# Two graph-attention layers on eight cores: the first key products by contraction chunks, and the first transfers issued without holding

## The chip, the cores and the metric

The kernel runs on the eight cores of one Trainium2 chip, each core on sixteen graphs of its own; the cores exchange nothing. The metric is device time in microseconds (us) of the slowest core.

## The reference

Two layers, each an attention over the 128 nodes of a graph, masked by one adjacency matrix, followed by a residual sum and a layer norm. The input `x` is 128 graphs of 128 nodes by 512 features, in float32.

```python
def _L0_gnn_ref(x, adj, Wq, bq, Wk, bk, Wv, bv, Wo, bo):
    q = (x @ Wq + bq).reshape(b, n, H, HD)
    k = (x @ Wk + bk).reshape(b, n, H, HD)
    v = (x @ Wv + bv).reshape(b, n, H, HD)
    scores = jnp.einsum('bqhd,bkhd->bhqk', q, k) / jnp.sqrt(jnp.float32(HD))
    scores = scores + (1.0 - adj)[None, None, :, :] * -1000000000.0
    attn = jax.nn.softmax(scores, axis=-1)
    out = jnp.einsum('bhqk,bkhd->bqhd', attn, v).reshape(b, n, d)
    return out @ Wo + bo
...
x = _layernorm(x + _L0_gnn_ref(x, adj, ...), axis=-1)
x = _layernorm(x + _L1_gnn_ref(x, adj, ...), axis=-1)   # the same, without Wo
return x
```

## The kernel before

A core's sixteen graphs are four quads of four graphs (512 tokens, T). A step s takes one quad through one layer: steps 0 to 3 are layer 0, steps 4 to 7 layer 1. In a step TensorE (PE) makes the keys of the quad, then the queries, the values of the first graph, the scores, the attention of the quad of the step before, the remaining values and, in layer 0, the output projection of the quad before. Its order is written out by hand; every other engine follows through semaphores.

Every float32 product is made of three products in a faster format: each operand is split into a high part (a cast) and a low part (the operand minus its high part), and high x high, high x low and low x high are summed in PSUM. The contraction over 512 features is four chunks of 128. A key tile (128 of the 512 output features, all 512 tokens) is therefore 4 x 3 matmuls of 512 columns, the keys of a step 48 of them, the queries 48 more (`feature_unit`, L515 in the profile).

Step 0 has a start of its own, since nothing is in the chip yet:

- VectorE (DVE) zeroes a tile and PE runs 30 matmuls of 256 columns on it (L720) ahead of any data.
- SyncE's queue (SP) brings `x` of the first quad, one graph (256 KB) a transfer (L325), and `Wk` by column blocks: four transfers of 256 KB, each of which reads 512 byte pieces, since a block is 128 of 512 columns (`load_key_columns`, L297). ScalarE's (ACT) queue brings the first column block. SP holds transfers back: column block 1 waits until the first graph has landed, the fourth graph until block 0 has, blocks 2 and 3 until the second graph has, and the two halves of `Wq` (512 KB each, L321) until block 1 and the third graph have.
- The splits are shared: high parts of graphs 0 and 2 on DVE (L903), of graphs 1 and 3 on ACT (L735); low parts of graphs 0 and 2 on GpSimd (POOL, L1152), of graphs 1 and 3 on DVE (L890). High parts of the key weights are ACT's (L731), their low parts DVE's (L885). The same for `Wq` at L739 and L880.
- PE makes the first two key tiles in halves of two graphs (`first_unit`, L493, 256 columns a matmul): tiles 0 and 1 for the first pair of graphs, then for the second pair. Then it makes key tiles 2 and 3 and the four query tiles whole (L515).

Behind that SP brings the small tiles, `Wv`, `x` of the second quad, `Wo` and so on; those that wait on SP wait in the order written.

Of the kernel before, what the change touches and what calls it, by code (L numbers as in the profile page):

```python
# [26 lines left out]
P = 128  # L27
NODES = 128
D = 512
# [18 lines left out]
def adj_resnorm_kernel(nc, x_tok, x_feat, adj, wts, biases, out):  # L48
# [3 lines left out]
    with ExitStack() as ctx:  # L52
# [96 lines left out]
        x_hi_act = sem("x_hi_act")  # L149
        x_hi_set = sem("x_hi_set")  # L150
        x_lo_first = sem("x_lo_first")
# [44 lines left out]
        X_BEFORE = -2  # L196
# [14 lines left out]
        def columns(t, u):  # L211
            return t[:, :, P * u:P * (u + 1)]

        def key_landing(u):
            return landing[u // 2][:, u % 2 * NC * P:(u % 2 + 1) * NC * P].rearrange("p (c n) -> p c n", c=NC)
# [80 lines left out]
        def load_key_columns(eng, u):  # L296
            eng.dma_start(key_landing(u), columns(wts["k0"].rearrange("(c p) n -> p c n", p=P), u)).then_inc(k_in[u], 16)  # L297
# [21 lines left out]
        def _(sp):  # L319
# [4 lines left out]
            def load_first_x(b):  # L324
                sp.dma_start(x_raw[b][:], x_feat[0, b]).then_inc(raw_in[b], 16)  # L325
# [6 lines left out]
            def load_raw(s, b, layer):  # L332
                if layer == 0:
                    src = x_feat[s, b]
                else:
                    src = x1_feat[s - G, b].rearrange("p r k -> p (r k)")

                    sp.wait_ge(x1_feat_out[b % 2], 64 * (2 * (s - G) + b // 2 + 1))


                if s > 1:
                    sp.wait_ge(x_lo_set, X_BEFORE + QB * (s - 1) + b + 1)
                elif b % 2 == 0:
                    sp.wait_ge(x_lo_set, b // 2 + 1)
                else:
                    sp.wait_ge(x_lo_first, b // 2 + 1)
                sp.dma_start(raw_of(b)[:], src).then_inc(raw_in[b], 16)

            def load_res(a, b):
                if a == LAST:  # L350

                    sp.wait_ge(x_lo_set, X_BEFORE + QB * (LAST + 1))
# [132 lines left out]
        def _(pe):  # L485
            def first_unit(u, m):

                tok = slice(m * T // 2, (m + 1) * T // 2)
                cols = slice(u * P, u * P + P)

                def product(wp, xp, first, last):
                    for c in range(NC):
                        end = pe.matmul(ring[K_BANK[u]][:, tok], wp[:, c, cols], xp[:, c, tok],  # L493
                                        start=(first and c == 0), stop=(last and c == NC - 1))
                    return end

                pe.wait_ge(x_hi_set, m + 1)
                pe.wait_ge(x_hi_act, m + 1)
                pe.wait_ge(k_hi_set, u + 1)
                product(w_hi["k"], xt_hi[0], True, False)  # L500
                pe.wait_ge(x_lo_set, m + 1)
                pe.wait_ge(x_lo_first, m + 1)
                product(w_hi["k"], xt_lo[0], False, False)
                pe.wait_ge(k_lo_set, u + 1)
                end = product(w_lo["k"], xt_hi[0], False, True)
                if m == 1:
                    end.then_inc(k_done, 1)


# [91 lines left out]
            def step(s):  # L601
# [4 lines left out]
                if not first:  # L606
                    pe.wait_ge(x_hi_set, X_BEFORE + QB * s + QB)
                    pe.wait_ge(x_lo_set, X_BEFORE + QB * s + QB)
# [3 lines left out]
                for m in range(NC):  # L612

                    if m == 0:
                        need(pe, masked_set, 2 * QB * s)
                    else:
                        need(pe, v_set, QB * a + m + 1)
                    if first and m < 2:
                        first_unit(0, m)
                        first_unit(1, m)  # L620
                        continue
                    if first:
                        pe.wait_ge(k_hi_set, m + 1)
                        pe.wait_ge(k_lo_set, m + 1)
                    keys(s, m)
                if first or turn:
                    pe.wait_ge(w_hi_set, 2 if first else 10)
                    pe.wait_ge(w_lo_set, 2 if first else 10)
                for m in range(NC):
# [37 lines left out]
            def last_step():  # L667
                a = LAST - 1
                masked = 2 * QB * LAST
                pe.wait_ge(x_hi_set, X_BEFORE + QB * LAST + QB)  # L670
                pe.wait_ge(x_lo_set, X_BEFORE + QB * LAST + QB)
# [47 lines left out]
            for n in range(30):  # L719
# [8 lines left out]
        def _(act):  # L728
            def key_high(u):
                act.wait_ge(k_in[u], 16)  # L730
# [561 lines left out]
```

## Time and profile before

| | us |
|---|---|
| median of 3 runs (389.39 to 410.61) | 390.27 |
| the profiled execution | 389.89 |
| its span, first to last instruction, slowest core (core 6) | 387.7 |
| spans of the eight cores | 385.0 to 387.7 |
| PE busy in the span of core 6 | 378.9 |
| first matmul, first key matmul, first query matmul on core 6 | 1.17, 7.40, 20.93 |

How to read it: the time of an execution is the slowest core's span plus some 2.2 us that lie outside it. A share of the span by engine says little here; what matters is what PE does in the first 21 us, and whether everything behind moves with it.

### The profile page before, as it was taken

What the parts mean: (1) busy time and instruction counts of PE and PEld (TensorE: products, weight loads), DVE (VectorE), ACT (ScalarE), POOL (GpSimd) and SP (SyncE); (2) the same over time, 40 slices, a digit from 0 to 9 for tenths busy, and PEclk for the clock granted to TensorE, in tenths of its full rate; (3) what the DMA queues carried; (4) which work ended last, traced back from release to release, by engine and by line L of the source; (5) the groups of instructions that cost most, each with busy time, mean ns of one, the idle gap of its engine ahead of it and who ended that gap; (6) DMA issues with size and microseconds to landing.
All of it is one profiled execution on the core that took longest, in us unless ns stands there. A gap on an engine that the chain in (4) does not pass through costs nothing.

```text
span 387.7 us, 7589 instructions; the slowest of 8 cores (385.0 to 387.7 us)
## 1 busy us (share of the span) xinstructions
PE 378.9 (98%) x2498; PEld 321.2 (83%) x2498; DVE 253.3 (65%) x936; ACT 213.6 (55%) x699; POOL 175.5 (45%) x173
## 2 busy tenths in 40 slices
PE   8899999999999999999999999999999999999994
PEld 7788888888888888889888898888888888888784
DVE  2663931586932869608589867792399529749975
ACT  2655963594233971428964269233495339538642
POOL 1131458045755429626208627664057404513662
PEclk9999999999999999999999999999999999999999
DMA  6899954613567044679342675356617771674784
GB/s 157 244 294 241 213 167 109 167 31 80 138 188 219 3 108 101 159 188 310 82 141 68 167 187 170 87 151 164 207 42 168 212 233 27 148 188 150 182 228 169
DMA packets 55191, 60.94 MB, mean 157 GB/s; under 512 B 6464, under 2 KB 39488, under 8 KB 55104
## 3 DMA queue, kind: packets, MB, share of 16 engines
q1 hardware_dynamic: 51168, 58.62, 56.9%
q10 hardware_dynamic: 3984, 1.84, 2.0%
q8 instruction: 20, 0.33, 0.4%
q14 instruction: 19, 0.16, 0.2%
HBM read 27.93 MB, written 15.73 MB: 113 GB/s over the span
## 4 chain that ended last, share of the span: by engine, by line
PE 87%; DMA 4%; DVE 3%; POOL 2%; issue 2%; ACTq 1%; ACT 0%; POOLq 0%
PE ring L515 44%; PE ring L524 30%; PE ring L551 8%; PE ring L562 6%; POOL prob L1162 2%; DMA x_raw<-x_feat 1%; DMA prob<-w_k 1%; DMA att_lo<-bv_row 1%; ACTq L311 1%; DVE norm L991 1%; PE ring L493 1%; DVE prob L925 1%; DVE x_raw L985 1%; DVE xt_lo L890 0%; POOL x_res L1182 0%
## 5 line engine op out<-in xcount | busy, mean ns | idle before, releaser
L1162 POOL TENSOR_TENSOR prob<-prob,inv_sum 128x512 f32<-128x512 f32 x64 | 66.9, 1071 | 103.3 <-DVE inv_sum L933 103.3
L925 DVE CUSTOM_DVE_ANT_0 prob<-ring,mask 128x128 f32<-128x128 f32 x256 | 55.3, 285 | 82.5 <-PE ring L551 82.5
L770 ACT ACTIVATE prob<-prob,neg_max 128x128 f32<-128x128 f32 x256 | 99.3, 405 | 11.6 <-DVE neg_max L925 11.6
L750 ACT ACTIVATE k_full<-ring,bk_col 128x512 f32<-128x512 f32 x32 | 37.3, 1220 | 61.6 <-PE ring L515 61.6
L1152 POOL TENSOR_TENSOR xt_lo<-x_raw,xt_hi 128x512 fp32r<-128x512 f32 x30 | 41.7, 1410 | 27.8 <-DVE xt_hi L903 27.8
L770 ACT ACTIVATION_READ_ACCUMULATOR prob<-prob,neg_max 128x1 f32 x256 | 52.4, 205 | 0.0
L756 ACT ACTIVATE q_full<-ring,bq_col 128x512 f32<-128x512 f32 x32 | 22.0, 689 | 54.4 <-PE ring L515 54.4
L515 PE MATMUL ring<-xt_lo,w_hi_q 128*128 128x512 f32 x128 | 49.8, 389 | 0.0
L515 PE MATMUL ring<-xt_hi,w_hi_q 128*128 128x512 f32 x128 | 49.8, 389 | 0.0
L515 PE MATMUL ring<-xt_hi,w_lo_q 128*128 128x512 f32 x128 | 49.8, 389 | 0.0
L524 PE MATMUL ring<-w_hi_v,xt_hi 128*128 128x512 f32 x124 | 49.4, 398 | 0.0
L524 PE MATMUL ring<-w_hi_v,xt_lo 128*128 128x512 f32 x124 | 48.3, 390 | 0.0
L524 PE MATMUL ring<-w_lo_v,xt_hi 128*128 128x512 f32 x124 | 48.3, 390 | 0.0
L515 PE MATMUL ring<-xt_hi,w_hi_k 128*128 128x512 f32 x120 | 46.8, 390 | 0.0
L515 PE MATMUL ring<-xt_lo,w_hi_k 128*128 128x512 f32 x120 | 46.7, 389 | 0.0
L515 PE MATMUL ring<-xt_hi,w_lo_k 128*128 128x512 f32 x120 | 46.7, 389 | 0.0
L1170 POOL TENSOR_TENSOR norm<-norm,minus_half 128x1 f32<-128x1 f32 x32 | 18.6, 582 | 47.7 <-DVE norm L997 44.7
L903 DVE CAST xt_hi<-x_raw 128x512 fp32r<-128x512 f32 x30 | 25.6, 892 | 9.4 <-DMA x_raw<-x_feat 9.4
L551 PEld LDWEIGHTS ring<-k_full,q_full 64*128 64x128 f32 x512 | 29.2, 188 | 2.8 <-issue 2.8
L551 PE MATMUL ring<-k_full,q_full 64*128 64x128 f32 x512 | 30.7, 275 | 0.0
L1157 POOL TENSOR_TENSOR x_res<-x_res,bo_row 128x512 f32<-128x512 f32 x16 | 20.1, 1284 | 21.5 <-DMA x_res<-x_tok 21.5
L524 PEld LDWEIGHTS ring<-w_hi_v,xt_hi 128*128 128x128 f32 x124 | 23.3, 188 | 5.9 <-issue 1.2
(94 smaller groups left out, 696.6 us busy)
## 6 DMA issues: line engine op xcount, KB each, us to landing
x_raw<-x_feat SPq DMA_DIRECT2D x32, 256.0 KB, 6.1
prob_t<-prob SPq DMA_DIRECT2D x64, 128.0 KB, 2.7
prob_t<-prob_t SPq DMA_DIRECT2D x60, 128.0 KB, 2.7
x_res<-x_tok SPq DMA_DIRECT2D x28, 256.0 KB, 4.8
x_feat<-x_turned SPq DMA_DIRECT2D x64, 64.0 KB, 2.1
x_tok<-x_res SPq DMA_DIRECT2D x16, 256.0 KB, 2.4
out<-x_res SPq DMA_DIRECT2D x12, 256.0 KB, 3.0
att_lo<-x_turned SPq DMA_DIRECT2D x24, 64.0 KB, 2.1
```

Source lines behind the costliest of these rows:

```text
L515: last = pe.matmul(ring[bank][:], wp[:, c, cols], xp[:, c, :], start=(c == 0 and n == 0), stop=(c == NC - 1 and n == 2))
L524: last = pe.matmul(ring[bank][:], xp, wp[:, c, :], start=(c == 0 and n == 0), stop=(c == NC - 1 and n == 2))
L551: last = pe.matmul(ring[2 * b + e][:, c * NODES:(c + 1) * NODES], q_full[rows, c, tok], k_full[rows, c, tok], start=True, stop=True)
L562: last = pe.matmul(ring[att_bank(a, b)][e * HD:(e + 1) * HD, c * NODES:(c + 1) * NODES], v_of(a, b)[:, h * HD:(h + 1) * HD], by_head(prob_ ...
L750: act.activation(key_columns(m), key_bank_view(s, m), ACT.Identity, bias=bk_col[layer_of(s)][:, m:m + 1]).then_inc(k_set, 1)
L756: act.activation(q_full[:, m, :], ring[m][:], ACT.Identity, bias=bq_col[layer_of(s)][:, m:m + 1]).then_inc(q_set, 1)
L770: last = act.activation(prob[b][:, i, n, :], prob[b][:, i, n, :], ACT.Exp, bias=neg_max[b][:, i, n:n + 1], scale=-1.0, accum_out=row_sum[b ...
L903: dve.tensor_copy(features(xt_hi[s % 2], b), raw_view(raw)).then_inc(x_hi_set, 1)
L925: last = dve.tensor_tensor_reduce(prob[b][:, i, n, :], score_bank(b, i)[:, n, :], mask[layer][:], -SCALE, BIG, ALU.add, ALU.min, neg_max[b ...
L1152: pool.tensor_tensor(features(xt_lo[s % 2], b), raw_view(raw), features(xt_hi[s % 2], b).bitcast(F32), ALU.subtract).then_inc(x_lo_set, 1)
L1157: pool.tensor_tensor(x_res[b][:], x_res[b][:], bo_row[:], ALU.add).then_inc(x_res_set, 1)
L1162: pool.tensor_tensor(prob[b][:, i], prob[b][:, i], inv_sum[b][:, i, :].unsqueeze(2).to_broadcast([P, NC, NODES]), ALU.mult).then_inc(norm_ ...
```

## The change

Step 0 is cut along the contraction instead of along the output and the tokens. A second copy of the first quad, `x_first`, is laid out on the host as four chunks of 128 features by 512 tokens, and `Wk` is brought as four row blocks (128 rows of 2 KB), so that chunk c of both gives one matmul of each of the three products to each of the four key tiles. The four key tiles grow in turn in four PSUM banks, three matmuls a chunk each. The queries are made in two passes, one for each half of `Wq`. SP and ACT issue `x`, `Wk` and `Wq` with no wait between. DVE makes all four high parts of `x`, POOL all four low parts; ACT keeps the high and DVE the low parts of the weights. The matmuls on zeroes fall from 30 to 22. The counts of the semaphores for `x` change with it (`X_BEFORE` goes, `x_hi_act` and `x_lo_first` go).

```diff
-            load_first_x(0)
-            load_first_x(1)
-            sp.wait_ge(raw_in[0], 16)
-            load_key_columns(sp, 1)
-            load_first_x(2)
-            sp.wait_ge(k_in[0], 16)
-            load_first_x(3)
-            sp.wait_ge(raw_in[1], 16)
-            load_key_columns(sp, 2)
-            load_key_columns(sp, 3)
-            sp.wait_ge(k_in[1], 16)
-            load_weight("q0", 0, landing[2], w_in[2])
-            sp.wait_ge(raw_in[2], 16)
-            load_weight("q0", 1, landing[3], w_in[3])
-            sp.wait_ge(raw_in[3], 16)
+            for c in range(2):
+                load_first_x(c)
+            for c in range(2, NC):
+                load_first_x(c)
+                load_key_rows(sp, c)
+            for i in range(2):
+                load_weight("q0", i, landing[2 + i], w_in[2 + i])
             for tile, n in ((bk_col[0], "bk0"), (bq_col[0], "bq0")):
                 sp.dma_start(tile[:], biases[n + "_col"]).then_inc(cols_in, 16)
-            sp.wait_ge(k_in[3], 16)
+            sp.wait_ge(raw_in[3], 16)
...
+            def first_keys():
+                def product(m, c, wp, xp, first=False, last=False):
+                    return pe.matmul(ring[K_BANK[m]][:], wp[:, c, m * P:(m + 1) * P], xp[:, c, :],
+                                     start=first, stop=last)
+                for c in range(NC - 1):
+                    pe.wait_ge(x_hi_set, c + 1)
+                    pe.wait_ge(k_hi_set, c + 1)
+                    for m in range(NC):
+                        product(m, c, w_hi["k"], xt_hi[0], first=(c == 0))
+                    pe.wait_ge(x_lo_set, c + 1)
+                    for m in range(NC):
+                        product(m, c, w_hi["k"], xt_lo[0])
+                    pe.wait_ge(k_lo_set, c + 1)
+                    for m in range(NC):
+                        product(m, c, w_lo["k"], xt_hi[0])
+                c = NC - 1
...
+                for m in range(NC):
+                    product(m, c, w_hi["k"], xt_hi[0])
+                    product(m, c, w_hi["k"], xt_lo[0])
+                    product(m, c, w_lo["k"], xt_hi[0], last=True).then_inc(k_done, 1)
...
+            def first_queries():
+                for i in range(2):
+                    pe.wait_ge(w_hi_set, i + 1)
+                    pe.wait_ge(w_lo_set, i + 1)
+                    for m in range(NC):
...
-            for n in range(30):
+            for n in range(22):
                 last = pe.matmul(ring[0][:, 0:2 * P], idle[:, 0:P], idle, start=True, stop=True)
...
-            load_key_columns(act, 0)
-            key_high(0)
-            first_x_high(1)
-            key_high(1)
-            first_x_high(3)
-            key_high(2)
-            key_high(3)
+            load_key_rows(act, 0)
+            load_key_rows(act, 1)
+            for c in range(NC):
+                key_high(c)
...
-            x_high(0, 0, x_raw[0])
-            key_low(0)
-            first_x_low(1)
-            x_high(0, 2, x_raw[2])
-            key_low(1)
-            first_x_low(3)
-            key_low(2)
-            key_low(3)
+            for c in range(NC):
+                first_x_high(c)
+                key_low(c)
...
-            x_low(0, 0, x_raw[0])
-            x_low(0, 2, x_raw[2])
+            for c in range(NC):
+                first_x_low(c)
```

## Rows read from the trace of the kernel before

**Rows 1.** Page, busy time of each engine, share of the span, instructions.

```profile
PE 378.9 (98%) x2498; PEld 321.2 (83%) x2498; DVE 253.3 (65%) x936; ACT 213.6 (55%) x699; POOL 175.5 (45%) x173
```

**Rows 2.** Chain that ended last, core 6: start us, us, what.

```profile
0.73 4.67 DMA prob<-w_k
...
5.42 5.33 DMA x_raw<-x_feat
...
12.99 2.63 PE ring L493 x20
15.62 16.35 PE ring L515 x72
...
46.85 13.37 PE ring L515 x59
```

**Rows 3.** The same chain on core 2.

```profile
13.31 16.35 PE ring L515 x72
```

**Rows 4.** Spans of the cores and their mean granted TensorE clock.

```profile
core 2: 385.1 us, clock 0.995
...
core 6: 387.7 us, clock 0.998
```

**Rows 5.** PE in order of time, core 6: start us, us, instructions, [idle before, releaser].

```profile
1.17 6.39 PE L720 MATMUL ring<-xt_lo 128*128 128x256 f32 x30 [1.17 <-DVE xt_lo L1130]
...
5.18 1.05 PE L720 MATMUL ring<-xt_lo 128*128 128x256 f32 x4
...
6.67 0.89 PE L720 MATMUL ring<-xt_lo 128*128 128x256 f32 x5
...
7.40 0.64 PE L493 MATMUL ring<-xt_hi,w_hi_k 128*128 128x256 f32 x4
...
10.24 0.71 PE L493 MATMUL ring<-xt_hi,w_hi_k 128*128 128x256 f32 x4 [1.24 <-ACT w_hi_k L731]
...
12.99 0.71 PE L493 MATMUL ring<-xt_lo,w_hi_k 128*128 128x256 f32 x4 [0.58 <-DVE xt_lo L890]
...
20.93 0.39 PE L515 MATMUL ring<-xt_hi,w_hi_q 128*128 128x512 f32 x1
```

**Rows 6.** Windows of core 6; the last two columns are DMA share and GB/s.

```profile
2.00:4.00 2.00, 2.00 (x11) 2.00 (x11) 0.13 (x1) 0.51 (x1) 0.00 (x0) 1.00 0.83 221
4.00:6.00 2.00, 2.00 (x11) 2.00 (x11) 0.30 (x1) 0.57 (x1) 1.28 (x1) 1.00 0.86 217
6.00:8.00 2.00, 2.00 (x15) 2.00 (x14) 1.39 (x2) 0.69 (x2) 0.00 (x0) 1.00 0.80 122
...
22.00:32.00 10.00, 10.00 (x45) 8.29 (x45) 5.99 (x6) 4.98 (x6) 5.45 (x4) 1.00 1.06 304
```

**Rows 7.** ACT, DVE and POOL in order of time, core 6, columns as in 5.

```profile
5.43 0.63 ACT L731 ACTIVATE w_hi_k<-prob 128x512 fp32r<-128x512 f32 x1 [2.92 <-DMA prob<-w_k]
6.21 0.63 ACT L735 ACTIVATE xt_hi<-x_raw 128x512 fp32r<-128x512 f32 x1 [0.15 <-DMA x_raw<-x_feat]
...
3.87 0.43 DVE L903 CAST xt_hi<-x_raw 128x512 fp32r<-128x512 f32 x1 [2.75 <-DMA x_raw<-x_feat]
...
11.44 1.41 DVE L890 TENSOR_TENSOR xt_lo<-x_raw,xt_hi 128x512 fp32r<-128x512 f32 x1 [0.29 <-ACT xt_hi L735]
...
15.87 2.58 DVE L880 TENSOR_TENSOR w_lo_q<-prob,w_hi_q 128x1024 fp32r<-128x1024 f32 x2 [1.51 <-ACT w_hi_q L739]
...
23.79 1.23 DVE L880 TENSOR_TENSOR w_lo_v<-prob_t,w_hi_v 128x1024 fp32r<-128x1024 f32 x1 [0.51 <-ACT w_hi_v L739]
...
4.45 1.28 POOL L1152 TENSOR_TENSOR xt_lo<-x_raw,xt_hi 128x512 fp32r<-128x512 f32 x1 [3.63 <-DVE xt_hi L903]
10.62 1.67 POOL L1152 TENSOR_TENSOR xt_lo<-x_raw,xt_hi 128x512 fp32r<-128x512 f32 x1 [4.89 <-DVE xt_hi L903]
25.50 5.45 POOL L1152 TENSOR_TENSOR xt_lo<-x_raw,xt_hi 128x512 fp32r<-128x512 f32 x4 [13.20 <-DVE xt_hi L903]
```

**Rows 8.** Tile x_raw, first 36 us: duration ns min/median/max, starts.

```profile
L903 DVE CAST xt_hi<-x_raw x6: 421/426/1519, 3.9 to 27.0; 128x512 fp32r<-128x512 f32 x6
```

More of the change, by code:

```diff
@@ L45, with adj_resnorm_kernel @@
 assert HD * 2 == P and NC * 2 == H and QB * NODES == 512
-def adj_resnorm_kernel(nc, x_tok, x_feat, adj, wts, biases, out):
+def adj_resnorm_kernel(nc, x_tok, x_feat, x_first, adj, wts, biases, out):
     G = x_feat.shape[0]
@@ L193, in adj_resnorm_kernel @@
         y_out = [sem(f"y_out{b}") for b in range(QB)]
-        X_BEFORE = -2
         LAST = 2 * G - 1
@@ L209, in half, with key_landing @@
             return t[:, 2 * h:2 * h + 2, :].rearrange("p c n -> p (c n)")
[L211 to L215, printed above, removed]
+        def key_landing(c):
+            return landing[c // 2][:, c % 2 * D:(c % 2 + 1) * D]
         def features(t, b):
@@ L485, in _ @@
         def _(pe):
[L486 to L507, printed above, removed]
+            def first_keys():
[14 more added lines that the diff above has]
+                c = NC - 1
+                pe.wait_ge(x_hi_set, NC)
+                pe.wait_ge(k_hi_set, NC)
+                pe.wait_ge(x_lo_set, NC)
+                pe.wait_ge(k_lo_set, NC)
+                for m in range(NC):
+                    product(m, c, w_hi["k"], xt_hi[0])
+                    product(m, c, w_hi["k"], xt_lo[0])
+                    product(m, c, w_lo["k"], xt_hi[0], last=True).then_inc(k_done, 1)
@@ new lines, in first_queries @@
+            def first_queries():
[3 more added lines that the diff above has]
+                    for m in range(NC):
+                        cols = slice(m * P, (m + 1) * P)
+                        for c in range(2 * i, 2 * i + 2):
+                            parts = [(w_hi["q"], xt_hi[0]), (w_hi["q"], xt_lo[0]), (w_lo["q"], xt_hi[0])]
+                            for n, (wp, xp) in enumerate(parts):
+                                last = pe.matmul(ring[m][:], wp[:, c, cols], xp[:, c, :],
+                                                 start=(c == 0 and n == 0), stop=(c == NC - 1 and n == 2))
+                        if i == 1:
+                            last.then_inc(q_done, 1)
@@ L611, in step @@
                     pe.wait_ge(w_lo_set, 8)
-                for m in range(NC):
+                if first:
+                    first_keys()
+                    first_queries()
+                for m in range(0 if first else NC):
                     if m == 0:
-                        need(pe, masked_set, 2 * QB * s)
+                        pe.wait_ge(masked_set, 2 * QB * s)
                     else:
[L617 to L624, printed above, removed]
+                        pe.wait_ge(v_set, QB * a + m + 1)
                     keys(s, m)
[L626 to L629, printed above, removed]
+                if turn:
+                    pe.wait_ge(w_hi_set, 10)
+                    pe.wait_ge(w_lo_set, 10)
+                for m in range(0 if first else NC):
                     if layer_of(s - 2) == 0:
@@ L728, in _, with key_high @@
         def _(act):
-            def key_high(u):
-                act.wait_ge(k_in[u], 16)
-                act.activation(columns(w_hi["k"], u), key_landing(u), ACT.Copy).then_inc(k_hi_set, 1)
-            def first_x_high(b):
-                act.wait_ge(raw_in[b], 16)
-                act.activation(features(xt_hi[0], b), raw_view(x_raw[b]), ACT.Copy).then_inc(x_hi_act, 1)
+            def key_high(c):
+                act.wait_ge(k_in[c], 16)
+                act.activation(w_hi["k"][:, c, :], key_landing(c), ACT.Copy).then_inc(k_hi_set, 1)
             def first_high(i):
@@ L1252, in build_program @@
     out = nc.dram_tensor("out", (quads, QB, NODES, D), F32, kind="ExternalOutput").ap()
-    adj_resnorm_kernel(nc, aps["x_tok"], aps["x_feat"], aps["adj"], {s: aps[f"w_{s}"] for s in FIRST + SECOND},
+    adj_resnorm_kernel(nc, aps["x_tok"], aps["x_feat"], aps["x_first"], aps["adj"], {s: aps[f"w_{s}"] for s in FIRST + SECOND},
                        {n.replace("b_", "b"): ap for n, ap in aps.items() if n.startswith("b_")}, out)
@@ L1269 @@
               .reshape(CORES, quads, QB, P, D))
+    x_first = (x_feat[:, 0].reshape(CORES, QB, P, BLK, NC, SQ).transpose(0, 4, 2, 1, 3, 5)
+               .reshape(CORES, NC, P, T))
     shared = {
@@ L1284 @@
         shared[f"b_{short}_col"] = np.ascontiguousarray(bias.reshape(NC, P).T)
-    per_core = [{"x_tok": np.ascontiguousarray(x_core[c]), "x_feat": np.ascontiguousarray(x_feat[c]), **shared}
+    per_core = [{"x_tok": np.ascontiguousarray(x_core[c]), "x_feat": np.ascontiguousarray(x_feat[c]),
+                 "x_first": np.ascontiguousarray(x_first[c]), **shared}
                 for c in range(CORES)]
```

46 lines of the change are left out of this document (21 added, 25 removed).

## Prediction

> **What bounds the kernel now.** I began with the page's busy times: PE is busy 98% of the span [rows 1], but that is an average, so the question for a change in step 0 is whether the rest of the run moves when step 0 moves. The chain that ended last answers it. On core 6 it runs through two transfers (the first column block of `Wk` from 0.73, then graph 3 of `x` from 5.42), and from 12.99 on it is PE alone [rows 2]; it leaves PE only at the very end, after the last scores. The reader is to see that the two DMA pieces lie in the first 11 us and that nothing interrupts PE behind them. The second witness is the comparison of cores. Core 2 reaches the same point of the program, its 72 whole key and query matmuls, at 13.31, core 6 at 15.62, 2.31 later [rows 2, 3], and their spans differ by 2.6 [rows 4]. So a delay of step 0 goes into the span at one for one, and a gain should come out of it the same way. That is the main premise.
>
> Then PE's own order of time on the slowest core [rows 5]. Matmuls on zeroes run from 1.17, the first key matmul starts at 7.40, there are waits of 1.24 us (for the high part of column block 1) and 0.58 us (for the low part of graph 3), and the first query matmul starts at 20.93. From 7.40 to 20.93 are 13.53 us. The 72 matmuls of 512 columns take 16.35 us [rows 2], 0.227 each, so 48 key matmuls of that size are 10.90. The excess of 2.63 is what waiting costs, with a little for the matmuls of 256 columns.
>
> **The change part by part.** *Fewer matmuls on zeroes.* They run 0.213 apart: from the one at 5.18 to the one at 6.67 are 7 steps, 1.49 us [rows 5]. That is 256 columns at 1.2 GHz, the lower of TensorE's two levels, though the granted clock of these windows reads 1.00 [rows 6]. The last ones before 7.40 come faster: from 6.67, five take 0.73, where five at 0.213 would take 1.07, so the rise to 2.4 GHz lies near 6.95. From 5.18 to 6.67 are eight places, and four more follow up to 7.40, so 5.18 is the 19th of the thirty and the 23rd is at 5.18 + 4 x 0.213 = 6.03. The key matmuls can start there, 1.37 us earlier than now. Up to 6.95 they run at half pace, which gives back (6.95 - 6.03) / 2 = 0.46.
>
> *Key matmuls in chunks.* The number of columns is the same, 48 x 0.227 = 10.90 at the higher level. The weights change with every matmul before and after, and the loads hide behind the matmuls (PEld 83% [rows 1]), so cycling through four banks is costed at 0; if that cover failed the nearest row, a matmul after a wait, adds 0.07 for a group of four (0.71 against 0.64 [rows 5]), under 1 us for all twelve groups. I take 0.1 for the boundaries of chunks.
>
> *Transfers.* The first chunk needs `x_first` 0 (SP) and rows 0 of `Wk` (ACT), 0.52 MB in flight together. Core 6 moved 221 GB/s from 2 to 4 us and 217 from 4 to 6, and 304 over 22 to 32, when much was queued [rows 6]. With 221 from 2.0 on, the pairs land at 4.4 and 6.7; then SP alone carries x 2, k 2, x 3, k 3 to 7.9, 9.1, 10.3 and 11.5, and the halves of `Wq` to 13.9 and 16.2. The upper end, 304, gives 8.9 for k 3. I take 221, as it was measured in the same start. That transfers of one queue land in order is read from graphs 0 and 1, issued one behind the other: cast starts at 3.87 and 6.21 [rows 7].
>
> *Splits.* ACT takes 0.63 for a high part of the weights, DVE 0.43 for a high part of x, POOL 1.28 to 1.67 for a low part [rows 7]; DVE takes 0.69 for a low part of the weights in quiet and 1.41 for the same form beside POOL [rows 7]. Chunk 0: weights cast by 5.0, x by 4.8, x low by 6.5 at the latest, weights low by 6.4. PE starts at 6.03 with high x high, which needs only the casts, and keeps busy at half pace until the others are there. Chunk 0 ends at 6.03 + 0.46 + 2.72 = 9.2; chunk 1 is needed then and was split by 8.8 (x low last, 6.7 + 0.43 + 1.67). Chunk 2, needed at 11.9, landed by 9.1. Chunk 3, needed at 14.65, landed at 11.5 and is split by 12.8. So the cover is 0.4 us at chunk 1 and 1.8 at chunk 3. The break-even for chunk 3 is a landing at 13.3, that is 2.1 MB in 11.3 us, 186 GB/s.
>
> *Queries.* The first half of `Wq` lands at 13.9, is cast and subtracted by 16.2 (half of the 2.58 for two [rows 7]); PE wants it at 17.4. The second half is wanted 5.4 later. Two passes cost nothing, since the number of matmuls is the same.
>
> *Queues that the steps are moved past.* SP now issues ten transfers without a wait, and its first wait, for x 3, is at 10.3 instead of 3.87. The masks and small columns are behind it as before. `Wv` still waits for the first half of `Wq`, which comes at 13.9, not 14.78; the low part of `Wv` was set at 25.0 [rows 7] for PE's use at 32.0 [rows 2], 7 us of cover against the 3.5 that PE gains. x of the second quad was split by 30.95 [rows 7] for a use at 46.85 [rows 2]: 16 us of cover. ACT's two issues stand before its table load and end well before the first landing.
>
> *Sum on core 6.* Queries start at 6.03 + 0.46 + 10.90 + 0.1 = 17.5 instead of 20.93: 3.4 to 3.5 us less. Span 387.7 - 3.45 = 384.25. The profiled execution took 389.89, 2.19 more than its span: 386.4. It lies 0.4 below the median of 390.27, which keeps one run well above the two others; 386.5 is my forecast for a median.
>
> A rule of the Trainium skill speaks against the new sharing of the splits: the page SBUF — State Buffer, section Who interferes with whom, says that DVE and GpSimd have one pair of SBUF ports in common as an exclusive lock, which DVE's two-input operations contend for when GpSimd reads SBUF. The trace agrees as far as DVE's 0.69 turned into 1.41 beside POOL [rows 7]. What that would do here is the first rival.
>
> **The rivals.** *DVE and POOL set the pace.* All four low parts of x are POOL's now, and DVE has eight operations beside them. DVE's worst rows are 1.52 for a cast [rows 8] and 1.41 for a subtraction, 2.93 a chunk, more than PE's 2.72. From 4.4 four chunks end at 16.1, not before 14.65: 1.5 more, 388.0. Against it: POOL is busy half the time, so not every operation of DVE meets it, and 0.43 + 0.69 + 1.28 one after another is still 2.4.
>
> *The landings set the pace.* Between 186 and 141 GB/s part of the gain goes; the mean of 2 to 8 us was 187 [rows 6], but that stretch held transfers back and read 512 byte pieces. At 160, k 3 lands at 15.1 and is split by 16.4: 388.2.
>
> *The landings make it slower.* At 141 GB/s k 3 lands at 16.9, chunk 3 starts at 18.2, and queries start where they do now. At 122, the rate of 6 to 8 us with a share of 0.80 [rows 6], k 3 lands at 19.2 and queries start at 23.2: 2.3 slower, 392.2. It would need the all-at-once queue of the two cores to slow each other throughout; 304 over ten full microseconds speaks against it.
>
> *The clock rises late.* Thirty matmuls without a pause stood before the rise. If PE waits at 6.03, for instance since rows 0 of `Wk` land only at 5.4 as now, the key matmuls run at half pace for longer: each microsecond costs 0.5. A rise at 10 gives 388.0; all 48 keys at 0.427 would end at 26.5, 395.4. For it: eight matmuls fewer. Against it: only a wait of a few tenths is in sight, and after the rise waits of 1.24 and 0.58 us did not bring the lower pace back (0.71 for four [rows 5]).
> The Trainium skill, TensorE: Matmul & The Clock Gate, What's actually happening, has the half rate as the resting state that sustained activity ends. The trace agrees: slow at first, fast near 6.95.
>
> *The gain is hidden further on.* If a step behind is late by itself, the time stays at 390. Core 2 shows that 2.3 of the 3.5 pass through; 7 and 16 us of cover speak for the rest.
>
> **How the numbers follow.** Forecast 386.5, chance 0.62, its own range 385.3 to 387.5: the lower end from a start at 304 GB/s and an earlier rise on the core that ends last. DVE and POOL 0.13, 388.0; landings between 141 and 186, 0.09, 388.2; below, slower than now, 0.03, 392.2; a late rise 0.06, 388 to 395; hidden 0.07, 390. From 384.9 (0.4 for the scatter of runs below 385.3) to 388.9, the first three cases with the bounds of their costs and part of the late rise are held, and some 0.15 is left out. A change of under 2%, 7.8 us, can hardly be told from none in this kernel. Faster by that would need queries at 13.1, which 10.9 us of key matmuls after a first landing at 3.87 do not allow: 0.01. Slower by 2%, 398, is beyond even the worst clock case: 0.02. The rest, 0.97, is within it.
>
> **What would show it.** First key matmul near 6.0; no idle time of PE over 0.2 us from there; first query matmul near 17.5 on every core, so that the spans lie closer together; k 3 landed before 13.3; spans about 366.7 longer than the start of queries. Wrong would be: an idle PE before a chunk, with POOL or DVE named as releaser (first rival) or a DMA (second and third); 0.427 between key matmuls past 8 us; a new wait of PE in step 1.

## The result, and the profile after

The changed kernel takes 409.69 us (median of seven executions, 409.44 to 411.8), the kernel before 389.82 (seven, 389.08 to 410.61, two of them above 410). The ratio is 1.0521, 95% interval 1.0483 to 1.0559: slower by 5%, where 386.5 was forecast. The profiled execution took 409.44.

The first view to read is the list of the cores, the one of [rows 4]: span and mean granted TensorE clock.

```profile
core 0: 406.9 us, clock 0.919
core 1: 407.2 us, clock 0.921
core 2: 407.2 us, clock 0.923
core 3: 406.3 us, clock 0.920
core 4: 384.4 us, clock 0.998
core 5: 383.6 us, clock 0.996
core 6: 406.9 us, clock 0.925
core 7: 405.4 us, clock 0.921
```

There are two kinds of cores. Cores 4 and 5 take 384.4 and 383.6, and 384.25 was forecast. The six others take 22 us more, and their clock is lower. They come in pairs: 0 and 1, 2 and 3, 6 and 7 share the low clock, 4 and 5 do without it. The page of core 1, one of the two longest, says when ([rows 1] have the busy times of such a page before); the digits are the granted clock in 40 slices of 10.2 us, and before all forty of them are 9:

```profile
PE 399.4 (98%) x2466; PEld 337.7 (83%) x2466; DVE 254.3 (62%) x936; ACT 212.6 (52%) x697; POOL 178.5 (44%) x175
...
PEclk9888888888888888899999999999999999999998
```

PE is busy for 20.5 us longer than on the slowest core before, with 32 instructions less, so it isn't waiting: each matmul takes longer. Windows of core 0, then of core 4, with the columns of [rows 6] (the clock is the third number from the end), give the edges:

```profile
10.00:11.00 1.00, 1.00 (x7) 0.81 (x6) 1.00 (x2) 0.00 (x0) 1.00 (x1) 1.00 1.02 379
11.00:12.00 1.00, 1.00 (x6) 0.83 (x5) 0.81 (x1) 0.63 (x1) 0.64 (x2) 0.92 1.02 389
12.00:13.00 1.00, 1.00 (x6) 0.82 (x5) 0.96 (x1) 0.32 (x2) 1.00 (x1) 0.81 0.99 249
...
140.00:160.00 20.00, 20.00 (x131) 17.14 (x130) 13.35 (x74) 16.54 (x77) 6.30 (x7) 0.81 0.24 55
160.00:180.00 20.00, 20.00 (x80) 16.63 (x79) 17.25 (x30) 4.28 (x4) 14.20 (x14) 0.86 0.45 115
180.00:200.00 20.00, 20.00 (x183) 17.39 (x184) 5.83 (x55) 8.76 (x31) 6.69 (x6) 1.00 0.85 246
```

```profile
12.00:13.00 1.00, 1.00 (x6) 0.83 (x5) 1.00 (x1) 0.64 (x1) 0.86 (x1) 1.00 0.68 220
...
140.00:160.00 20.00, 20.00 (x90) 16.57 (x89) 17.26 (x30) 5.01 (x5) 14.64 (x14) 1.00 0.54 134
```

On core 0 the clock falls from 1.00 (2.4 GHz) to 0.81 between 11 and 12 us, in the middle of the key matmuls, and comes back near 175. On cores 2 and 3 the fall is near 11, on 6 and 7 near 13.5. What this does to single matmuls is in PE's order of time, core 0 first, then core 4 (columns of [rows 5]):

```profile
6.03 1.46 PE L471 MATMUL ring<-xt_hi,w_hi_k 128*128 128x512 f32 x4
...
10.07 1.07 PE L471 MATMUL ring<-xt_lo,w_hi_k 128*128 128x512 f32 x4
...
11.93 1.22 PE L471 MATMUL ring<-xt_hi,w_hi_k 128*128 128x512 f32 x4
...
15.35 0.43 PE L471 MATMUL ring<-xt_lo,w_hi_k 128*128 128x512 f32 x1
15.61 0.43 PE L471 MATMUL ring<-xt_hi,w_lo_k 128*128 128x512 f32 x1
...
18.24 0.43 PE L505 MATMUL ring<-xt_hi,w_hi_q 128*128 128x512 f32 x1
```

```profile
6.32 1.56 PE L471 MATMUL ring<-xt_hi,w_hi_k 128*128 128x512 f32 x4
7.71 1.09 PE L471 MATMUL ring<-xt_lo,w_hi_k 128*128 128x512 f32 x4
...
15.70 0.39 PE L471 MATMUL ring<-xt_hi,w_lo_k 128*128 128x512 f32 x1
15.93 0.39 PE L471 MATMUL ring<-xt_hi,w_hi_k 128*128 128x512 f32 x1
...
17.97 0.39 PE L505 MATMUL ring<-xt_hi,w_hi_q 128*128 128x512 f32 x1
```

Matmuls of 512 columns start 0.262 us apart on core 0 from 11.9 on, 0.227 apart on core 4. Over some 164 us (11.6 to 175.4) that costs 164 x (1 - 0.227 / 0.262) = 22 us, and the spans differ by 22.5. The fall of the clock is nearly the whole of the difference.

In executions above 420 us, of either kernel, four cores of one half of the chip run low for part or all of the time; they are left out of all counts below.

### The profile page after: what moved, and what is told of

Its sections match the earlier page's. It is cut to its first block, busy times and chain, and to the rows that moved or that the text cites. A ratio compares the mean times of both kernels' runs of the same rounds, so it can differ in the third digit from the quotient of the medians.

```text
span 407.2 us, 7521 instructions; the slowest of 8 cores (383.6 to 407.2 us)
## 1 busy us (share of the span) xinstructions
PE 399.4 (98%) x2466; PEld 337.7 (83%) x2466; DVE 254.3 (62%) x936; ACT 212.6 (52%) x697; POOL 178.5 (44%) x175
## 4 chain that ended last, share of the span: by engine, by line
PE 90%; POOL 3%; DVE 3%; issue 2%; DMA 1%; POOLq 0%; ACT 0%
PE ring L515 39%; PE ring L524 31%; PE ring L551 8%; PE ring L562 6%; PE ring L505 3%; PE ring L471 3%; POOL prob L1150 2%; DMA prob<-w_k 1%; POOL x_res L1170 1%; DVE norm L979 1%; DVE prob L913 1%; DVE x_raw L973 1%; POOL norm L1158 0%; DVE norm L983 0%; DVE x_res L968 0%
## 5 line engine op out<-in xcount | busy, mean ns | idle before, releaser
L524 PE MATMUL ring<-w_hi_v,xt_hi 128*128 128x512 f32 x124 | 51.5, 415 | 0.0
L524 PE MATMUL ring<-w_hi_v,xt_lo 128*128 128x512 f32 x124 | 50.4, 407 | 0.0
L524 PE MATMUL ring<-w_lo_v,xt_hi 128*128 128x512 f32 x124 | 50.4, 406 | 0.0
L1135 POOL TENSOR_TENSOR xt_lo<-x_raw,xt_hi 128x512 fp32r<-128x512 f32 x28 | 38.7, 1400 | 15.3 <-DVE xt_hi L891 15.3
L515 PE MATMUL ring<-xt_hi,w_lo_q 128*128 128x512 f32 x112 | 45.0, 402 | 0.0
L515 PE MATMUL ring<-xt_lo,w_hi_q 128*128 128x512 f32 x112 | 45.0, 402 | 0.0
L515 PE MATMUL ring<-xt_hi,w_hi_q 128*128 128x512 f32 x112 | 45.0, 402 | 0.0
L551 PEld LDWEIGHTS ring<-k_full,q_full 64*128 64x128 f32 x512 | 31.3, 200 | 3.0 <-issue 3.0
L551 PE MATMUL ring<-k_full,q_full 64*128 64x128 f32 x512 | 32.9, 287 | 0.0
L524 PEld LDWEIGHTS ring<-w_hi_v,xt_lo 128*128 128x128 f32 x124 | 24.7, 200 | 5.2
```

Source lines behind the costliest of these rows:

```text
L515: last = pe.matmul(ring[bank][:], wp[:, c, cols], xp[:, c, :], start=(c == 0 and n == 0), stop=(c == NC - 1 and n == 2))
L524: last = pe.matmul(ring[bank][:], xp, wp[:, c, :], start=(c == 0 and n == 0), stop=(c == NC - 1 and n == 2))
L551: last = pe.matmul(ring[2 * b + e][:, c * NODES:(c + 1) * NODES], q_full[rows, c, tok], k_full[rows, c, tok], start=True, stop=True)
L1135: pool.tensor_tensor(features(xt_lo[s % 2], b), raw_view(raw), features(xt_hi[s % 2], b).bitcast(F32), ALU.subtract).then_inc(x_lo_set, 1)
```

## Experiments

Each chip answers differently, so a kernel is compared only with others of the same chip (which chip the first measurement ran on isn't on record). The measure is how many of the four pairs of cores lose their clock in an execution (mean under 0.97). The kernel before does so too: 410.61 and 410.57, two of its seven times in the first measurement, are what one or two such pairs make of it, judging by 410.5 to 411.7 in the five executions on the third chip in which one or two of its pairs fell. "First key" is the start of the first key matmul on the eight cores of the profiled execution.

| kernel | first key, us | pairs fallen | time: median, us | ratio (95%), undisturbed executions unless marked |
|---|---|---|---|---|
| change, first measurement | 5.45-7.02 | 24 of 28 | 409.69 | 1.0521 (1.0483-1.0559), fallen |
| **first chip:** before | 6.57-7.47 (earlier profile) | 0 of 68 | 389.88 | |
| e1, 30 zero matmuls | 6.10-7.16 | 13 of 24 | 409.27 | all fallen |
| e2, transfers held | 5.39-6.74 | 5 of 16 | 409.49 | one of four not fallen: 388.12 |
| e3, before, transfers not held | 6.13-8.67 | 0 of 40 | 389.2 | 0.9998 (0.9982-1.0014) |
| e4, before, 44 zero matmuls | 7.81-8.78 | 0 of 40 | 390.3 | 1.0014 (0.9999-1.0028) |
| **second chip:** before | | 0 of 116 | 390.65 | |
| e5, 44 zero matmuls | 7.86-9.11 | 0 of 40 | 389.5 | 0.9971 (0.9952-0.999) |
| e6, halves of 256 columns | 5.30-7.23 | 0 of 40 | 388.75 | 0.9953 (0.9933-0.9973) |
| e7, tile by tile | 6.47-8.81 | 1 of 36 | 390.83 | 1.0007 (0.9991-1.0023) |
| e8, low parts shared | 5.25-6.84 | 0 of 36 | 389.01 | 0.9967 (0.9937-0.9997) |
| **third chip:** before | | 0 of 32 | 389.5 | |
| e9, change | 5.28-7.05 | 15 of 20 | 409.38 | 1.051 (1.0495-1.0526), fallen |
| e10, halves of 256 | 5.22-7.22 | 11 of 16 | 410.33 | all fallen |
| e11, tile by tile | 6.55-7.86 | 5 of 24 | 400.56 | 1.0042 (1.0026-1.0058) |
| e12, low parts shared | 5.20-6.56 | 18 of 24 | 409.69 | 1.0526 (1.0497-1.0555), fallen |
| **fourth chip:** before | | 0 of 100 | 390.49 | |
| e13, change | 5.79-7.58 | 0 of 20 | 389.39 | 0.9943 (0.9919-0.9967) |
| e14, 44 zero matmuls | 7.88-9.21 | 1 of 36 | 389.63 | 0.997 (0.9949-0.9991) |
| e15, before, 22 zero matmuls | 5.78-7.45 | 0 of 36 | 391.29 | 1.0014 (0.9991-1.0037) |
| e16, change's order, all waits | 6.50-8.50 | 4 of 40 | 391.18 | 1.0005 (0.9992-1.0019) |
| **third chip again:** before | | 6 of 64 | 391.11 | |
| e17, change | 5.26-6.83 | 20 of 24 | 409.39 | 1.0509 (1.0466-1.0552), fallen |
| e18, 44 zero matmuls | 7.90-9.16 | 11 of 48 | 410.68 | 0.9988 (0.996-1.0016) |

**Which part of the change does it? The first chip.** e1 puts the eight zero matmuls back:

```diff
-            for n in range(22):
+            for n in range(30):
```

> The changed kernel with 30 matmuls on zeroes again instead of 22; nothing else. In the changed kernel most cores show a granted clock of 0.81 from about 11 to 14 us on until about 174 us, and cores 4 and 5, where it stayed at 1.00, span 384. Theory 'unbroken entry': the clock is lowered where the key matmuls on real data start at the full pace and run on without a break. Here they start near 7.4 and still run unbroken: most cores at 0.81 again, 409 to 412 us. Rival 'shorter warm-up': with 22 the rise to the full pace meets real data, with 30 zeroes. Then the cores stay near 1.00 and the time is 386 to 388 us.

All six executions fell, 13 pairs of 24. So the eight zero matmuls that were taken out aren't what is missing. (The change itself wasn't run on this chip, so whether 13 of 24 here, or 5 of 16 below, is fewer than its share stays open.) In the list of cores of its profile the pairs without a fall have the spans that the change has:

```profile
core 0: 406.4 us, clock 0.924
...
core 2: 384.8 us, clock 0.995
```

e2 holds the transfers back behind earlier landings as before, but moves the same chunks:

```diff
             load_first_x(0)
             load_first_x(1)
+            sp.wait_ge(raw_in[0], 16)
+            load_key_rows(sp, 1)
             load_first_x(2)
+            sp.wait_ge(k_in[0], 16)
             load_first_x(3)
+            sp.wait_ge(raw_in[1], 16)
...
```

> The changed kernel with the transfers held back in the order and with the waits of the kernel before, row blocks in place of column blocks, only block 0 on ScalarE's queue; matmuls, splits and the 22 matmuls on zeroes as in the change. Theory 'unbroken entry': PE now waits between chunks (some tenths to 1.5 us each), so the granted clock stays at 1.00 on most cores and the time is 387 to 391 us. Rival 'transfers': full transfers beside the matmuls bring the clock down; with holding, also 387 to 391. Rival 'form' (four banks by chunks, 512 columns) and rival 'shorter warm-up': still 0.81 on most cores, 409 to 412 us.

Three of four fell. e3 is the opposite edit on the kernel before, all six holds out:

```diff
             load_first_x(0)
             load_first_x(1)
-            sp.wait_ge(raw_in[0], 16)
             load_key_columns(sp, 1)
             load_first_x(2)
-            sp.wait_ge(k_in[0], 16)
             load_first_x(3)
-            sp.wait_ge(raw_in[1], 16)
...
```

> The kernel before with one edit: all transfers of x, Wk by column blocks, and Wq issued on SyncE's queue with no wait between. Theory 'unbroken entry': the key matmuls of the first two tiles still wait for graph 1 to 3 and for column block 1, but less; clock at 1.00 on some cores and 0.81 on others, 386 to 411 us. Rival 'transfers': most cores at 0.81, 409 to 412 us. Rivals 'form' and 'shorter warm-up': 1.00 as before, 387 to 390 us.

None of 40 fell, and the time is that of before. Transfers without holds are neither needed for the fall nor enough for it, and by themselves they bring nothing. e4 lets the kernel before start its keys late, so that more splits are done by then:

```diff
-            for n in range(30):
+            for n in range(44):
```

> The kernel before with 44 matmuls on zeroes instead of 30, so that the keys start near 9.1 us, when nearly all their operands are there, and run without the waits of 1.24 and 0.58 us. Theory 'unbroken entry': 0.81 on most cores, 409 to 412 us, though nothing of the form, the transfers or the splits is changed. Rivals 'form', 'shorter warm-up' and 'transfers': 1.00 on most cores as before, 389 to 391 us, since the end of the keys hardly moves on the slowest core.

None of 40 fell. In its profile PE runs through on cores 0, 2, 5 and 7 and waits once on the four others, 0.21 to 0.74 us before 12.3 to 12.6. So keys without a wait until past 11 us aren't enough either, when they start near 8 us and keep the old order; no pair had both of its cores without a wait.

**The second chip: four variants that hardly fall.** e5 is the same edit of 22 zeros into 44 in the change. e6 splits each product into two halves of 256 columns. e7 lets one key tile grow after another within a chunk and so waits for all four parts of a chunk at once. e8 gives the low parts of x of chunks 1 and 3 back to DVE.

```diff
-                    return pe.matmul(ring[K_BANK[m]][:], wp[:, c, m * P:(m + 1) * P], xp[:, c, :],
-                                     start=first, stop=last)
+                    for t in range(2):
+                        tok = slice(t * T // 2, (t + 1) * T // 2)
+                        end = pe.matmul(ring[K_BANK[m]][:, tok], wp[:, c, m * P:(m + 1) * P], xp[:, c, tok],
+                                        start=(first and t == 0), stop=(last and t == 1))
+                    return end
```

```diff
                     pe.wait_ge(x_hi_set, c + 1)
                     pe.wait_ge(k_hi_set, c + 1)
+                    pe.wait_ge(x_lo_set, c + 1)
+                    pe.wait_ge(k_lo_set, c + 1)
                     for m in range(NC):
                         product(m, c, w_hi["k"], xt_hi[0], first=(c == 0))
-                    pe.wait_ge(x_lo_set, c + 1)
-                    for m in range(NC):
                         product(m, c, w_hi["k"], xt_lo[0])
-                    pe.wait_ge(k_lo_set, c + 1)
-                    for m in range(NC):
                         product(m, c, w_lo["k"], xt_hi[0])
```

```diff
             for c in range(NC):
                 first_x_high(c)
+                if c % 2:
+                    dve.wait_ge(x_hi_set, c + 1)
+                    dve.tensor_tensor(xt_lo[0][:, c, :], x_raw[c][:], xt_hi[0][:, c, :].bitcast(F32), ALU.subtract
+                                      ).then_inc(x_lo_first, 1)
                 key_low(c)
...
-            for c in range(NC):
+            for c in (0, 2):
                 first_x_low(c)
```

> The changed kernel with 44 matmuls on zeroes instead of 22, as the fourth run did it to the kernel before: the keys start near 9 us and run unbroken, when the first two chunks are split and half of the transfers have landed. So far the granted clock fell to 0.81 in 24 of 28 pairs of cores with the change as it is (four pairs an execution, seven executions), in 13 of 24 with 30 zeroes, in 5 of 16 with held transfers, in none of 80 with the two variants of the kernel before. Theory 'form' (what the 48 key matmuls are: 512 columns, four banks in turn, one product after the other): the form is the same, so 0.81 on a good part of the pairs, 409 to 412 us. Theory 'all at once' (key matmuls start while splits and transfers run at their height): with the later start 1.00 on nearly all pairs, 387 to 390 us.

> The changed kernel with each key matmul cut in two of 256 columns, which is what the kernel before had for its first two tiles; order, banks, splits and transfers as in the change. The keys get longer by some 0.7 us. Theory 'form', if it is the 512 columns: 1.00 on most pairs, 386 to 389 us. Theory 'form', if it is the banks or the order, and theory 'all at once': 0.81 on most pairs, 409 to 412 us.

> The changed kernel with another order inside a chunk: for each of the four tiles high x high, high x low, low x high in a row, in one bank, as in all later key and query matmuls; PE waits for all four splits of a chunk before it starts it. Theory 'form', if it is the order or the change of bank at every matmul: 1.00 on most pairs, 386 to 389 us. Otherwise, and by 'all at once': 0.81 on most pairs, 409 to 412 us; since the first chunk waits for the low part of x (near 6.2 to 7.9 us), somewhat fewer pairs than with the change would not surprise either theory.

> The changed kernel with the low parts of x of chunks 1 and 3 on VectorE again, so that GpSimd makes two of them and not four. Theory 'all at once', if GpSimd beside VectorE is what is too much: clearly fewer pairs at 0.81, time 386 to 389 us where none is. Theory 'form': 0.81 on most pairs, 409 to 412 us.

One pair of 152 fell, and the change itself wasn't run on this chip. Each variant looked like a cure, and without a control none can be told from a chip that doesn't fall. So three of them were run again beside the change itself.

**The same variants with a control.**

> The changed kernel itself, unedited, on the chip on which the next three run. None of the four kernels of the last call showed the fall of single pairs of cores to 0.81 in more than one of ten executions, but they ran on another chip than the calls before, and the change itself was not among them. Theory 'it is in the kernel': 0.81 on most pairs here too, 409 to 412 us. Rival 'it is in the chip': pairs at 1.00, and the time is the forecast one, 385 to 388 us.

> The changed kernel with each key matmul cut in two of 256 columns, as the sixth run, beside the change on one chip. Theory 'form' (512 columns at once from the first key matmul on): 1.00 on nearly all pairs where the change has 0.81, 386 to 390 us. Theory 'all at once' (splits, transfers and matmuls together): 0.81 on about as many pairs as the change. Rival 'it is in the chip': both alike.

> The changed kernel with the tiles of a chunk made one by one, as the seventh run, beside the change on one chip. Theory 'form' by 512 columns: 0.81 on as many pairs as the change or, since its first chunk starts later, on about half. By the order or the change of bank: 1.00. Rival 'it is in the chip': like the change.

> The changed kernel with the low parts of chunks 1 and 3 on VectorE, as the eighth run, beside the change on one chip. Theory 'all at once' by GpSimd beside VectorE: clearly fewer pairs at 0.81 than the change. Theory 'form': as many. Rival 'it is in the chip': like the change.

On this chip the change falls in all executions, and so do the halves of 256 and the shared low parts: on these counts (11 of 16 and 18 of 24 against 15 of 20) the size of the matmul and the division of the splits show no difference. Tile by tile falls in three of six, 5 pairs of 24 against 15 of 20. It differs in the order of the matmuls and in the longer waits ahead of a chunk, by which its keys also start later. Its profile shows besides the half pace of my fourth rival. PE on its core 4, and two of its windows:

```profile
7.82 0.77 PE L471 MATMUL ring<-xt_hi,w_hi_k 128*128 128x512 f32 x1 [2.51 <-DVE w_lo_k L872]
...
9.23 0.63 PE L471 MATMUL ring<-xt_hi,w_hi_k 128*128 128x512 f32 x1
9.66 0.63 PE L471 MATMUL ring<-xt_lo,w_hi_k 128*128 128x512 f32 x1
...
10.91 0.40 PE L471 MATMUL ring<-xt_lo,w_hi_k 128*128 128x512 f32 x1
```

```profile
4.00:5.00 1.00, 1.00 (x10) 1.00 (x10) 0.00 (x0) 0.00 (x0) 0.00 (x0) 1.00 1.45 168
...
8.00:9.00 1.00, 1.00 (x3) 0.82 (x4) 0.55 (x2) 0.43 (x1) 0.91 (x1) 0.50 1.32 311
```

After an idle time of 2.51 us the matmuls run 0.43 apart, at 1.2 GHz, until 10.5, and the granted clock reads 0.50. It isn't a late rise: from 4 to 5 us ten zero matmuls of 256 columns had run, which is the pace of 2.4 GHz. Before and the change as first measured are at 2.4 GHz by 8.

**Start, number of zeros and waits, with a control.** e14 repeats e5, e15 is before with 22 zero matmuls instead of 30, and e16 keeps the change's order with four growing tiles but waits for all four parts of a chunk at its head (the first two added lines of e7's diff, without its change of order).

> The changed kernel, unedited, as control on the chip of the next three: 0.81 on 60 to 90% of the pairs and 409 to 412 us by every theory, unless the chip is one that hardly shows the fall.

> The changed kernel with 44 matmuls on zeroes, so that PE is at full pace on zeroes for 2 to 4 us before the keys start near 9 us. Theory 'order' (chunk by chunk over four banks): 0.81 on about half of the pairs or more, 409 to 412 us. Theory 'early start' (the step to unbroken real matmuls comes right at the rise of the clock, in the first 7 us): none or few, 389 to 390 us.

> The kernel before with 22 matmuls on zeroes instead of 30 and nothing else: its keys start near 6 us and then wait as before, some tenths longer. Theory 'early start': 0.81 on a part of the pairs (some 3 in 10, as with held transfers), 409 to 412 us in the executions with any. Theory 'order': none, 389 to 390 us.

> The changed kernel with its order (one product over four tiles, then the next), but PE waits for all four splits of a chunk before it starts the chunk, as in the tile-by-tile variant, which had 5 of 24 pairs. Theory 'order': 0.81 on 60 to 90% of the pairs as in the control. Theory 'early start': about 2 in 10 as tile by tile, since the first key matmul comes 0.3 to 2 us later and the chunks are parted by waits; 390 to 391 us where none is.

The chip hardly falls, with 0 of 20 for the control, and 4 of 40 for e16 is too few to tell from that; the question of the waits against the order isn't answered. But here the gain of the change itself is to be had: 0.9943, about 2.2 us, with spans from 383.1 to 388.8 in the profiled execution.

**The late start on the chip that falls.**

> The changed kernel, unedited, as control: 0.81 on 60 to 90% of the pairs and 409 to 412 us on a chip like those of the first and third call, no single pair and 387.9 to 391 us on one like that of the fourth call.

> The changed kernel with 44 matmuls on zeroes, keys from near 9 us on. Beside a control with the fall: theory 'early start' says none or few pairs at 0.81 and 389 to 390 us, 0.997 of the kernel before as on the chips of the second and fourth call; theory 'order' says half of the pairs or more, 409 to 412 us. Beside a control without the fall: 389 to 390 us by both, and the question stays open.

20 pairs of 24 against 11 of 48, with one edit, 22 zero matmuls to 44. It starts the keys near 8 to 9 us and makes the fall rarer; whether by the later start or by the longer run of zeros, no run separates. It doesn't remove it: 8 of 12 executions still have a pair that falls. All eight cores of e17's profiled execution fall, none of e18's; one line of each, e17 first:

```profile
core 0: 406.6 us, clock 0.923
```

```profile
core 2: 387.0 us, clock 0.998
```

Where it doesn't fall, most of the gain is gone (0.9988, e18; 0.997, e14). No version that was run is reliably ahead of both kernels.

**What stays open.** With fewer zeros and earlier keys the chance is higher, but e1 starts about when before does (6.10 to 7.16 against 6.57 to 7.47) and falls in 13 of 24 where before has 0 of 68. So something else in the new step 0 adds to it: the four tiles growing in turn, or the fewer waits of PE. e4 (late and mostly unbroken) and e11 (order and waits at once) don't separate these. Waits alone don't keep a core from falling: on core 6 of e12 PE idles 1.45 us, and the clock falls with that of core 7 within the same microsecond, from 10 to 11 (0.93 in that window, 0.81 in the next).

```profile
10.44 1.28 PE L477 MATMUL ring<-xt_hi,w_hi_k 128*128 128x512 f32 x4 [1.45 <-ACT w_hi_k L734]
```

Nor does an early start single out the pair within an execution: in the first profile of the change pair 4 and 5 starts at 6.32 and 5.45 and is the one that keeps its clock.

## Why the prediction was wrong

**The main premise failed.** "A delay of step 0 goes into the span at one for one, and a gain should come out of it the same way." That rests on every duration behind step 0 being the one of the trace before, where the mean granted clock of every core is 0.995 or more; I wrote that for the windows of [rows 6] and never made it a condition. On pair 4 and 5, where it held, the step is right: spans were to be 366.7 longer than the start of the queries, and on core 4 they are, 384.4 - 17.97 = 366.4. On core 0 it is 406.9 - 18.24 = 388.7. The clock rival was only about a late rise to 2.4 GHz, at most 395; a fall after the rise was among no rivals, and the range held no such time.

The signs were there. The three times of before contained 410.61, which I set aside as one run well above the others. The change has 409.4 to 411.8 in every execution of its first measurement. The Trainium skill, TensorE: Matmul & The Clock Gate, Seeing it yourself, describes a limiter that takes a whole die to 13/16 of the clock for dense matmuls on several of its cores, and holds it while the load lasts. The trace agrees with the level, 0.81. It differs in the rest: here a pair of cores falls and another pair on the same die keeps 1.00 (4 and 5 beside 6 and 7), the clock is back near 175 under the same load, and before runs eight cores at 1.00 for a whole span. By the page's rule for the whole run, 384 x 0.262 / 0.227 gives some 443, an estimate; the change was 409.69.

**Key matmuls and zeros: right.** The first was to start at 6.03; on the eight cores it starts at 5.45 to 7.02, on core 0 at 6.03. Half pace was to give back 0.46: the first four on core 4 take 7.71 - 6.32 = 1.39 instead of 0.91, that is 0.48. From first key to first query were to be 11.46; core 4 takes 11.65, with no wait of PE in the profile. Its chain, which answers to [rows 2], is PE alone:

```profile
1.17 5.06 PE ring L716 x22
...
6.32 11.81 PE ring L471 x48
18.13 10.88 PE ring L505 x48
```

**Landings: right for the last, off for the first.** The queries were to start near 17.5 on every core, with the spans closer together than before; in e13, where no pair falls, they start at 16.75 to 20.18, and the spans lie 5.7 us apart (2.7 before). The casts of the first rows of `Wk` were to start at 4.4. ACT's first key cast on core 0, and then on core 6:

```profile
4.41 0.63 ACT L727 ACTIVATE w_hi_k<-prob 128x512 fp32r<-128x512 f32 x1 [1.48 <-DMA prob<-w_k]
```

```profile
6.24 0.63 ACT L727 ACTIVATE w_hi_k<-prob 128x512 fp32r<-128x512 f32 x1 [3.31 <-DMA prob<-w_k]
```

Core 6 moved 159 GB/s from 4 to 6 us where I had taken 221, then 275 and 320. Its PE waits 0.79, core 1's 1.27, and the first key matmul there is at 7.02 and 6.93. The fourth rows of `Wk` were to land at 11.5 and are cast at 11.37 on core 0 and 12.02 on core 4. A wait for late first rows brought back the half pace on a single core: on core 3 of e13 PE idles for 1.96, the granted clock reads 0.50 from 9 to 11 us, and the first twelve key matmuls take until 11.99. I had argued from waits of 1.24 and 0.58 that waits don't bring it back.

```profile
7.58 1.55 PE L471 MATMUL ring<-xt_hi,w_hi_k 128*128 128x512 f32 x4 [1.96 <-ACT w_hi_k L727]
...
10.64 1.52 PE L471 MATMUL ring<-xt_hi,w_lo_k 128*128 128x512 f32 x4
11.99 0.40 PE L471 MATMUL ring<-xt_hi,w_hi_k 128*128 128x512 f32 x1
```

**Splits: the cover was nearly used up, but the first rival cost only tenths.** DVE and POOL do slow each other, as it assumed. DVE on core 0, then POOL and PE on core 4:

```profile
10.30 1.51 DVE L879 CAST xt_hi<-x_raw 128x512 fp32r<-128x512 f32 x1
12.04 1.68 DVE L874 TENSOR_TENSOR w_lo_k<-prob,w_hi_k 128x512 fp32r<-128x512 f32 x1 [0.23 <-ACT w_hi_k L727]
```

```profile
13.23 1.68 POOL L1140 TENSOR_TENSOR xt_lo<-x_raw,xt_hi 128x512 fp32r<-128x512 f32 x1 [0.36 <-DVE xt_hi L879]
15.16 0.47 PE L471 MATMUL ring<-xt_hi,w_hi_k 128*128 128x512 f32 x1
```

On core 0 the last subtraction ends at 13.72 and chunk 3 starts at 15.09, a cover of 1.4 (1.8 forecast), but there PE runs at 0.81. On cores 4 and 5, at the full pace, the last split ends at 14.91 and 13.75 and chunk 3 starts at 15.16 and 13.90, right behind it. PE loses 0.08 and 0.24 us at that boundary, not the 1.5 of the rival.

**The cover further on: missed.** I named 7 and 16 us for the steps behind. A third chain had less, in step 1 some 1.7 on core 5 of before (its last transfer, issued at 69.5, lands 2.6 later; the scores that wait for it start at 73.78): the masked scores of step 1 wait for the turned probabilities of step 0, which SP sends as DMAs and which don't come earlier when PE does. First DVE and SP's queue on core 5 of e13, then the same of the kernel before:

```profile
70.34 0.29 DVE L913 CUSTOM_DVE_ANT_0 prob<-ring,mask 128x128 f32<-128x128 f32 x1 [8.36 <-DMA prob_t<-prob]
...
43.41 20.16 SPq L359 DMA_DIRECT2D prob_t<-prob_t  x8
65.70 4.98 SPq L359 DMA_DIRECT2D prob_t<-prob  x8
```

```profile
72.08 0.29 DVE L925 CUSTOM_DVE_ANT_0 prob<-ring,mask 128x128 f32<-128x128 f32 x1 [10.72 <-PE ring L551]
...
46.32 16.69 SPq L369 DMA_DIRECT2D prob_t<-prob_t  x8
65.09 5.00 SPq L369 DMA_DIRECT2D prob_t<-prob  x8
```

Before, DVE waits for PE; in the changed kernel it waits for the DMA. SP issues the first of the transfers 2.9 us earlier and ends issuing 0.6 later; the slowest of them lands 15.1 us after its issue, where it was 12.6 before. PE then waits for the masked scores; the list of waits of core 5 of e13 (us in total, times, longest):

```profile
PE ring L562 <- DVE neg_max L913: 3.7, 2, 2.5
```

Of the 3.7 us, 1.2 lie in step 1, at 74.8. The other 2.5 lie near 352, in a later step, where this chain had nothing to spare (in the kernel before PE waits 0.26 there on core 5): the last transfer, issued at 347.7, lands 3.9 later. Behind that wait the granted clock falls, to a mean of 0.80 from 355 to 360, and matmuls of 512 columns start 0.43 apart, at 1.2 GHz, until 357.

```profile
352.70 1.14 PE L562 MATMUL ring<-prob_t,v_first 128*64 128x128 f32 x16 [2.50 <-DVE neg_max L913]
```

On core 0 of the same execution such waits are 0.7; core 5 is its slowest core (388.8 against 383.9). The span is 371.4 longer than the start of the queries on core 5, 369.1 on cores 1 and 4, and 366.3 to 366.5 on the five others: on three cores the gain didn't come out at one for one. This rival, a gain hidden further on, had 0.07. On a chip without the fall the change gains 2.2 us (0.9943), where 3.8 (390.27 to 386.5) were forecast; how much of the rest is this chain and how much the late landings, e13's one profile, the slowest of its five counted executions, doesn't say.

## What to carry to other kernels

A price taken from the trace before holds only under the clock of that trace: where one of the runs lies far above the others, look at the granted clock core by core and treat a fall as a case of its own with a price in the forecast. Compare a variant that seems to cure it only with the uncured kernel on the same chip, since one chip showed 20 of 24 falls and another 0 of 20 for the same code. And when PE is moved earlier, look for the DMA chains that PE's consumers wait for: what passes through the memory doesn't move by the same amount.

## What the runs showed of the hardware

The granted clock has a level of 0.81 beside 1.00 and 0.50. In the profiles of the change and of e1, e2, e9, e11, e12 and e17 it comes to both cores of a pair within 0.3 us, 10 to 14 us after the start, and ends 159 to 164 us later (core 0: 11.6 to 175.4; core 6: 13.4 to 173.7; all worked out from the mixed clock of a window). The profile of e10 shows two other falls: cores 2 and 3 are at 0.81 from 6.8 to 201, and cores 0 and 1 fall to 0.81 near 349 and don't come back, so a fall isn't tied to step 0; the latter pair, with a mean of 0.979, isn't among the counted ones. A loss of 19% of clock costs the 512-column matmul 15.5% more time (0.227 to 0.262), and not 23%: at 1.00 it takes 0.227 although 512 columns at 2.4 GHz are 0.213, so part of its time doesn't scale; 0.262 is 512 columns at 0.81 of 2.4 GHz.
